# A recommender kernel: part of its first dot products to GpSimd, w8 folded between the first two poolings, x reloaded at other steps

## The diff under test

In the first two stages part 1 of the four parts of x is multiplied with both vectors by GpSimd, into memory of its own, and summed by ScalarE; VectorE does the other three parts, 42 dot products in place of 56, and reads the vector u from PSUM there. The masks, the constants and the sums for g move out of VectorE's opening, partly to GpSimd. w8's folding with w6 stands between the poolings of stages 0 and 1 and has banks of its own. The steps of `DOTS` and `HEAD` are new: stage 2 reaches to step 4 and its pooling to step 6, where it stood ahead of step 0. The slots of stage 1 are reloaded at step -13 and not at step 0, and a stage whose slots come free between steps 0 and 42 is reloaded one part every four steps and not four parts at once.

```diff
-    DOTS = [(-34, -27), (-27, -20), (-20, -4), (0, 18), (18, 34), (34, 50), (50, 60), (60, 70), (70, 80), (80, 92),
+    DOTS = [(-34, -27), (-27, -20), (-20, 4), (4, 20), (22, 46), (46, 55), (55, 64), (64, 73), (73, 82), (82, 92),
             (105, 119), (128, 142), (151, 165), (174, 188), (197, 211), (220, 234)]
...
+    HEADED, POOLED = 2, 1
+    ROWS = [[(t // T, t % T, hd) for t in range(TT) for hd in range(2) if s >= HEADED or t // T != POOLED]
+            for s in range(NS)]
...
-    HEAD = {0: (0, 2, 3, 3, 3, 6, 7, 7, 8, 0, 0, 0, 0), 1: (0, 1, 1, 2, 2, 6, 6, 6, 7, 7, 7, 7, 7)}
+    HEAD = {0: (0, 1, 3, 3, 3, 6, 7, 7, 8, 0, 0, 0, 0), 1: (0, 0, 0, 1, 1, 5, 5, 5, 5, 5, 8, 8, 9)}
...
-    W68 = -23
+    FOLD_MM, FOLD_OUT = DOTS[0][1] + 2, DOTS[1][1] - 1
+    SUMS = {0: DOTS[0][1] - 1, 1: DOTS[1][1] - 4}
+    G = DOTS[1][1]
+    FIRST_W7 = G + 2
...
-    def x_free(s):
-        return 0 if s == 1 else DOTS[s][1] + X_FREE
+    def x_load_step(n):
+        s, j = X_BEFORE[n] // PARTS, X_BEFORE[n] % PARTS
+        first = DOTS[s][1] + X_FREE
+        return first + 4 * j if 0 < first < SHIFT else first
...
-            for n in range(XSLOTS):
+            for n in range(HEADED * PARTS):
                 x_load(n)
             rows_in(w5sb[:, 0:NCH], w5[0:E, :], w_in)
...
+            for n in range(HEADED * PARTS, XSLOTS):
+                x_load(n)
...
+            pool.wait_ge(u_ready, 2)
+            for s in range(HEADED):
+                n = s * PARTS + POOLED
+                pool.wait_ge(x_in[X_SLOT[n]], 16 * X_COUNT[n])
+                for hd in range(2):
+                    if s >= 1:
+                        pool.wait_ge(head_sum, 2 * (s - 1) + hd + 1)
+                    nc.gpsimd.tensor_tensor(headed[:, hd], xring[:, X_SLOT[n]],
+                                            ubc[:, hd, 0:E].unsqueeze(1).to_broadcast([P, T, E]),
+                                            ALU.mult).then_inc(head_product, 1)
+            pool.wait_ge(v_in, 32)
+            nc.gpsimd.tensor_tensor(vp, vl, vr, ALU.mult).then_inc(g_ready, 1)
...
+            def head_sums(s):
+                for hd in range(2):
+                    act.wait_ge(head_product, 2 * s + hd + 1)
+                    for t in range(T):
+                        row, k = headed[:, hd, t], POOLED * T + t
+                        ins = nc.scalar.activation(row, row, ACT.Copy, accum_out=dots[s % 3][:, hd, k:k + 1])
+                    ins.then_inc(head_sum, 1)
...
             def exps(s):
-                act.wait_ge(dots_done, TT * (s + 1))
+                act.wait_ge(dots_done, PAIRS[s + 1])
+                if s < HEADED:
+                    act.wait_ge(head_sum, 2 * (s + 1))
```

More of the change, by code:

```diff
@@ L125, in rec_kernel @@
     TT = PARTS * T
-    XROWS = 2 * TT
     XSLOTS = 9
@@ L167, in rec_kernel @@
                NU * (n // BUFS) + LAST_USE[n % BUFS] < POS]
-    DOTS = [(-34, -27), (-27, -20), (-20, -4), (0, 18), (18, 34), (34, 50), (50, 60), (60, 70), (70, 80), (80, 92),
+    DOTS = [(-34, -27), (-27, -20), (-20, 4), (4, 20), (22, 46), (46, 55), (55, 64), (64, 73), (73, 82), (82, 92),
             (105, 119), (128, 142), (151, 165), (174, 188), (197, 211), (220, 234)]
     START = DOTS[0][0]
-    ROWS = [(t // T, t % T, hd) for t in range(TT) for hd in range(2)]
+    HEADED, POOLED = 2, 1
+    ROWS = [[(t // T, t % T, hd) for t in range(TT) for hd in range(2) if s >= HEADED or t // T != POOLED]
+            for s in range(NS)]
+    PAIRS = [sum(len(rows) // 2 for rows in ROWS[:s]) for s in range(NS + 1)]
     WIDE = 10
@@ L201, in ended, with by_step @@
         return [b for b in range(NBT) if END[b] - 1 + back == q]
-    def x_rows(s, q):
+    def by_step(n, s, q):
         a, z = DOTS[s]
-        return XROWS * min(max(q + 1 - a, 0), z - a) // (z - a)
+        return n * min(max(q + 1 - a, 0), z - a) // (z - a)
     LATER = 11
@@ L318, in rec_kernel @@
         vl, vr, vp = (scratch[:, k * NT * VC:(k + 1) * NT * VC] for k in range(3))
-        w8a, w6T = (scratch[:, 3 * NT * VC + k * NCH * E:3 * NT * VC + k * NCH * E + NCH * (E + k)].rearrange(
+        last = (WSLOTS - 1) * WCOLS
+        w8a, w6T = (scratch[:, last + k * NCH * E:last + k * NCH * E + NCH * (E + k)].rearrange(
             "p (c e) -> p c e", c=NCH) for k in range(2))
+        headed = lefts[:, 0:2 * T * E].rearrange("p (h t e) -> p h t e", h=2, t=T)
         A_ROWS, B_ROWS = P + 64, P + 96
@@ L331, in rec_kernel @@
         acc, pooled, side = bank[0:4], bank[4:6], bank[6:8]
+        ups = acc[2:4]
+        folds = (acc[0], acc[1], pooled[1])
         setup_in = sem("setup_in")
@@ L339, in rec_kernel @@
         u_ready = sem("u_ready")
+        head_product = sem("head_product")
+        head_sum = sem("head_sum")
+        fold_mm = sem("fold_mm")
+        fold_out = sem("fold_out")
         g_ready = sem("g_ready")
@@ L359, in rec_kernel @@
         h_ready = sem("h_ready")
-        h_rows = sem("h_rows")
         a_ready = sem("a_ready")
@@ L479, in _ @@
             sp.dma_start(w8b[:], w8[E:E + 2 * P, :].rearrange("(c p) n -> p c n", p=P)).then_inc(w_in, 16)
-            sp.wait_ge(vconsts, 7)
             sp.dma_start(wlast[64:64 + REST, :], w8[E + 2 * P:2 * E, :]).then_inc(w_in, 16)
@@ L489, in _ @@
                     s_load(1)
-                for n in [n for n in range(XSLOTS, NS * PARTS) if x_free(X_BEFORE[n] // PARTS) == q]:
+                for n in [n for n in range(XSLOTS, NS * PARTS) if x_load_step(n) == q]:
                     x_load(n)
@@ L517, in _ @@
                                          base=0, pattern=[[-1, P]], channel_multiplier=1))
+            pool.wait_ge(u_ready, 2)
[10 more added lines that the diff above has]
+            nc.gpsimd.tensor_tensor(vp, vl, vr, ALU.mult).then_inc(g_ready, 1)
+            step(nc.gpsimd.memset(lastone[:], 1.0))
+            step(nc.gpsimd.memset(lastone[:, 0:REST], 0.0))
+            step(nc.gpsimd.memset(wlast[32:64, :], 0.0))
+            step(nc.gpsimd.memset(hC[32:64], 1.0))
             def again(b, row, src, s):
@@ L585, in pool_rows @@
                     pe.wait_ge(pool_out, s - 1)
+                if s == 1:
+                    pe.wait_ge(fold_out, NCH)
                 pe.wait_ge(wts_done, 2 * (s + 1))
+                pe.wait_ge(vconsts, 5)
                 dst = pooled[s % 2]
@@ L597, in mix @@
             def mix(b):
+                pe.wait_ge(w_in, 16 * 12)
                 pe.wait_ge(side_ev, ops[0])
@@ L609, in fold_w8 @@
                 pe.wait_ge(w_in, 16 * 12)
-                pe.wait_ge(vconsts, 7)
-                for o, n in CHUNKS:
-                    dst = side_bank()
+                pe.wait_ge(consts, 6)
+                for (o, n), dst in zip(CHUNKS, folds):
                     if o + n == E:
@@ L618, in fold_w8 @@
                                        start=(c == 0 and n <= P and o + n <= E), stop=(c == NCH - 1))
-                    mm.then_inc(side_mm, 1)
+                    mm.then_inc(fold_mm, 1)
             def unit(p):
@@ L654, in _ @@
             pe.wait_ge(setup_in, 32)
-            pe.wait_ge(vconsts, 3)
+            pe.wait_ge(vconsts, 2)
             for hd in range(2):
-                pe.matmul(side[hd][:, 0:E + 1], w2bc[:, hd, :], w1T[:, hd, :],
+                pe.matmul(ups[hd][:, 0:E + 1], w2bc[:, hd, :], w1T[:, hd, :],
                           start=True, stop=True).then_inc(set_mm, 1)
             pe.wait_ge(consts, 2)
-            pe.wait_ge(u_ready, 2)
-            pe.wait_ge(vconsts, 6)
             for q in range(START, STOP):
@@ L667, in _ @@
                     pool_rows(s)
-                if q == W68:
+                if q == FOLD_MM:
                     fold_w8()
@@ L733, in features_out @@
                 src = side_bank()
-                act.wait_ge(h_rows, 1)
+                act.wait_ge(consts, 6)
                 hA = left_of("A", b)
@@ L745, in folded_out @@
             def folded_out():
-                act.wait_ge(vconsts, 7)
+                act.wait_ge(consts, 6)
                 for c, (_, n) in enumerate(CHUNKS):
-                    src = side_bank()
+                    act.wait_ge(fold_mm, c + 1)
                     dst = wlast[0:n + 1, :] if c == 2 else w68[:, c, :]
-                    cp(dst, src[0:n + 1 if c == 2 else n, 0:E]).then_inc(side_ev, 1)
+                    cp(dst, folds[c][0:n + 1 if c == 2 else n, 0:E]).then_inc(fold_out, 1)
             def f7_turned(b):
@@ L794, in sums @@
                 ins.then_inc(l_summed, 1)
+            act.wait_ge(u_ready, 2)
             act.dma_start(vl, vleft).then_inc(v_in, 16)
             act.dma_start(vr, vright).then_inc(v_in, 16)
-            act.wait_ge(u_ready, 2)
             for q in range(START, STOP):
                 for s in range(NS):
-                    for r in range((x_rows(s, q - 1) + 1) // 2, (x_rows(s, q) + 1) // 2):
+                    for r in range(by_step(TT, s, q - 1), by_step(TT, s, q)):
                         absolute(s, r)
```

(41 more changed lines are left out.)

## The program it belongs to

```python
def _attn_pool(x, mask, w_a, b_a, w_b):
    score = jnp.exp((x @ w_a + b_a) @ w_b)
    score = jnp.where(mask == 0, PAD, score)
    p = jax.nn.softmax(score, axis=1)
    return jnp.einsum('bne,bn->be', x, p[..., 0])
mask = jnp.sign(jnp.sum(jnp.abs(x), axis=2))[..., None]
q1 = _attn_pool(x, mask, w1, b1, w2)
q2 = _attn_pool(x, mask, w3, b3, w4)
h = jnp.concatenate([q1, q2], axis=1) @ w5 + b5
f6 = h @ w6 + b6
iu, ju = jnp.triu_indices(E, k=1)
g = (v @ v.T)[iu, ju]
cross = h[:, iu] * h[:, ju] * g           # 44,850 pairs for each user
f7 = cross @ w7 + b7
out8 = jnp.concatenate([f6, f7], axis=1) @ w8 + b8
return jnp.einsum('bu,bku->bk', out8, label_embedding)
```

## Where the time went without the edit

| what | before |
|---|---|
| median of 3 runs | 1808.92 us |
| profiled execution, its own time | 1805.83 us |
| span of its profile | 1803.7 us |
| TensorE busy | 1584.3 us (88%) |
| VectorE busy | 1431.6 us (79%) |
| ScalarE busy | 963.3 us (53%) |
| GpSimd busy | 117.1 us (6%) |
| DMA | 615.15 MB, mean 341 GB/s |
| chain that ended last | PE 75%, DMA 13%, DVE 6%, ACT 4% |
| of it, on single lines | w7 matmuls (L637) 67%, arrival of w7 10% |

### Its profile

One profiled execution on the slowest core, in us unless ns is written; L12 is line 12 of the kernel. 1 busy time (PEld: TensorE's weight loads), 2 busy tenths in 40 slices (PEclk: granted clock), 3 DMA queues, 4 the chain that ended last, 5 costly groups with the idle time before them and its releaser, 6 DMA issues.

```text
span 1803.7 us, 24829 instructions
## 1 busy us (share of the span) xinstructions
PE 1584.3 (88%) x6936; PEld 1150.9 (64%) x6936; DVE 1431.6 (79%) x5557; ACT 963.3 (53%) x2857; POOL 117.1 (6%) x87
## 2 busy tenths in 40 slices
PE   0668899999999999999999999999999999988500
PEld 0245577677777777777777777677777777765300
DVE  8878778795499899989988986667777667678855
ACT  4356677665464565556464733444444434433685
POOL 0000000000000000000000000000000000001475
PEclk9779999999999999999999999999999999999855
DMA  7397876767789999998999999999899989999997
GB/s 288 136 368 287 301 293 241 262 256 257 304 302 344 417 360 392 365 416 339 398 353 396 392 351 402 393 331 336 340 390 370 339 318 402 323 376 408 364 418 311
DMA packets 140670, 615.15 MB, mean 341 GB/s; under 512 B 17504, under 2 KB 44253, under 8 KB 110069
## 3 DMA queue, kind: packets, MB, share of 16 engines
q1 hardware_dynamic: 106181, 368.24, 53.5%
q10 hardware_dynamic: 32176, 242.32, 34.9%
q0 software_dynamic: 2176, 3.01, 0.5%
HBM read 609.70 MB, written 3.79 MB: 340 GB/s over the span
## 4 chain that ended last, share of the span: by engine, by line
PE 75%; DMA 13%; DVE 6%; ACT 4%; issue 1%; POOL 0%; ACTq 0%; SPq 0%; DVEq 0%; POOLq 0%
PE bank L637 67%; DMA wring<-in_w7p 10%; PE bank L590 4%; DMA stream<-in_label 3%; DVE junk L873 2%; ACT stream L793 2%; PE bank L603 2%; DVE stream L994 2%; ACT wring L782 1%; ACT absjunk L705 1%; DVE cring L973 1%; PE bank L650 1%; PE bank L579 0%; PE bank L617 0%; PE bank L651 0%
## 5 line engine op out<-in xcount | busy, mean ns | idle before, releaser
L637 PE MATMUL bank<-wring,cring 128*128 128x300 f32 (+1 forms) x5616 | 1447.6, 419 | 38.6 <-ACT wring L782 24.3
L637 PEld LDWEIGHTS bank<-wring,cring 128*128 128x128 f32 (+1 forms) x5616 | 1067.8, 191 | 400.9 <-issue 44.3
L782 ACT ACTIVATE wring<-wring,gcol 128x300 f32<-128x300 f32 x1403 | 644.8, 532 | 721.8 <-DMA wring<-in_w7p 421.9
L973 DVE TENSOR_TENSOR cring<-lefts,sring 128x1024 f32<-128x1024 f32 (+2 forms) x312 | 371.3, 1190 | 192.6 <-PE bank L637 192.1
L994 DVE SCALAR_TENSOR_TENSOR stream<-stream,out 128x300 f32<-128x300 f32 x1200 | 489.5, 463 | 0.0
L873 DVE SCALAR_TENSOR_TENSOR junk<-stream,ubc 128x300 bf16<-128x300 f32 x896 | 363.4, 462 | 19.5 <-DMA stream<-in_x 19.5
L705 ACT ACTIVATE absjunk<-stream 128x300 bf16<-128x300 f32 x448 | 196.0, 440 | 1.7 <-issue 0.5
L590 PE MATMUL bank<-stream,wts 128*32 128x300 f32 x896 | 67.2, 456 | 57.6 <-DVE small L915 57.6
L994 DVE SCALAR_TENSOR_TENSOR stream<-stream,bank 128x300 f32<-128x300 f32 x215 | 87.1, 460 | 36.5 <-DMA stream<-in_label 36.4
L994 DVE DVE_READ_ACCUMULATOR stream<-stream,out 128x1 f32 x1200 | 95.4, 80 | 0.0
L550 POOL TENSOR_TENSOR stream<-stream,out 128x1500 f32<-128x1500 f32 x25 | 84.0, 3358 | 96.3 <-DMA stream<-in_label 96.3
(11 more groups left out here) (72 smaller groups left out, 309.2 us busy)
## 6 DMA issues: line engine op xcount, KB each, us to landing
stream<-in_label SPq DMA_DIRECT2D x320, 750.0 KB, 9.3
wring<-in_w7p ACTq DMA_DIRECT2D x169, 1200.0 KB, 8.8
stream<-in_x SPq DMA_DIRECT2D x64, 1050.0 KB, 14.5
sring<-hrows SPq DMA_DIRECT2D x152, 256.0 KB
wring<-in_w7p ACTq DMA_DIRECT2D x14, 900.0 KB, 8.1
wring<-in_w7p ACTq DMA_DIRECT2D x13, 600.0 KB, 4.6
wring<-in_w7p ACTq DMA_DIRECT2D x8, 750.0 KB, 7.8
wring<-in_w7p ACTq DMA_DIRECT2D x5, 1050.0 KB, 7.2
```

The lines of the kernel that those rows point to most:

```text
L637: mm = pe.matmul(acc[b % 4][:, 0:E], cring[0:rows, p % CSLOTS, b % 2, j0 + j, :], w, start=(p == BEGIN[b] and j == 0), stop=(p == END[b] - ...
L782: ins = nc.scalar.activation(w, w, ACT.Copy, scale=gcol[:, t:t + 1])
L973: nc.vector.tensor_tensor(cut(cring, p % CSLOTS, j0), in0, cut(sring, nb % SSLOTS, j0), ALU.mult).then_inc(c_ready, 1)
```

## Measured

The edit saved 1.2% of the run time.

The changed kernel took 1789.87 us (median of 4 runs, 1787.83 to 1793.00) against 1808.68 us before: ratio 0.9883, 95% interval 0.9855 to 0.9911, or 18.8 us less. The forecast was 1776 us.

The account below looks back on a forecast made before the run. The prediction took the dot-product and pooling chain to bound the head, w7 loads at full DMA the stretch to step 42, and TensorE the rest. It summed 1809 - 24 - 9 + 2 = 1776 us, 1763 to 1794 in 8 of 10 cases.

Parts of the forecast that it names:

- minus 24 us for this part: Ahead of the first w7 matmul: unit 0 starts at 83 us in place of 107.4, minus 24 us.
- 16 us at the pooling of stage 1: Head: both stages end near 49 us, so stage 1's pooling comes at 54 us, 16 us earlier.
- 8 us behind h: From h at 73 us, unit 0 waits only for h's store and reload and ScalarE's stage 2 rows: 83 us.
- let ScalarE set the pace of stages 0 and 1: Head: ScalarE carries most, 18.5 us of sums a stage, so from 10.7 us both stages end near 49 us.
- GpSimd's products are hidden: Head: GpSimd's products take 4.7 us each, 19 us for four, hidden.
- Minus 9 us in the solo stretch: Up to step 42: 4.2 MB of x moved into idle DMA time and single reloads block w7 less, minus 9 us.
- Denser stages cost 2 us: Steps 46 to 82: denser dot products may cost 2 us.
- What is gained early stays gained: Behind step 42 TensorE is the limit, so an early gain is kept; no size of its own.
- The rival way: Solo stretch's end stays near 230 us; stage 2's work and denser stages cost 12 us: 1821 us; slower by over 0.5%: 0.03.

Follow-up runs that it names:

- the stages spread out: The changed kernel with stages 4 to 8 at (20, 34), (34, 50), (50, 60), (60, 70), (70, 80); 1786.39 us, ratio 0.9848 to the kernel before.
- GpSimd kept apart: The changed kernel with masks built before GpSimd's first product and its product for g after stage 0's weights; 1788.87 us, ratio 0.9890 to the kernel before.

## Looking back

### Why it got faster, and why by 19 us and not by 33

**The main cause.** The change is worth what it saves ahead of the first matmul with w7, which started at 81.5 us in place of 107.4 us, 25.9 us earlier. The traces divide this into three links. The pooling of stage 1 started 13.4 us earlier (56.6 us for 70.0). From there to the first piece of h passed 12.2 us in place of 17.4, 5.2 us less. From that piece to the first matmul with w7 passed 12.7 us in place of 20.1, 7.4 us less, since stage 2's pooling no longer stands between them and only the store and reload of h are waited for.

The forecast had minus 24 us for this part: 16 us at the pooling of stage 1, nothing from there to h, and 8 us behind h. The sum came out, but not link by link. The 5.2 us in the middle had no term, and they are the granted clock almost alone: that pooling took 4.7 us in place of 6.6 (clock 0.79 in place of 0.56), and the mixing matmuls for h 3.9 us in place of 7.0 (1.00 in place of 0.52). They made up for a first link that was 2.6 us short. That is luck, and it isn't the same in each execution: a variant whose program is the same up to step 20 ran the mixing matmuls in 6.5 us, had h 3.3 us later, stored and reloaded it in 7.7 us in place of 10.9, and began with w7 at 81.6 us all the same. The forecast also let ScalarE set the pace of stages 0 and 1; the exponentials of stage 1 started at 51.7 us, upon VectorE's last dot product.

**What each part is worth.** With one part undone at a time, the first matmul with w7 came at these times in place of 81.5 us: with stage 2's dot products and pooling back ahead of it at 92.5 us, 11.0 us later, of which 2.5 us are a lower granted clock; with all dot products of stages 0 and 1 on VectorE at 87.0 us, 5.5 us later; with ScalarE's copy of the folded w8 back ahead of its last sums at 87.0 us, 5.5 us later; with the old reload steps of x at 77.7 us, 3.8 us earlier. These don't add up to a division of the 25.9 us, as the parts share a chain and the clock and the store of h moved in each run. That the first dot product starts at 6.7 us and not at 13.3 wasn't tried alone. In the time itself the parts can hardly be told apart: the ratios to the kernel before lie from 0.985 to 0.993, with intervals that touch that of the changed kernel (0.9855 to 0.9911).

**"GpSimd's products are hidden" was wrong.** Four products of 4.6 and 3.9 us run beside VectorE, as forecast, but three operations of VectorE took 4.47, 1.63 and 2.16 us where they take 0.2 us alone, each to the end of a product of GpSimd. That is 7.7 us lost against 11 us of dot products taken off VectorE, and leaves 3.3 us. With those dot products back on VectorE, its last one and the pooling of stage 1 came 2.8 us later, which agrees. With the masks built before GpSimd's first product, and its product for g put off, the copy fell to 0.18 us and the two others followed the products that they now met. The dot products themselves stayed at 0.46 us. The Trainium skill, page "SBUF — State Buffer", says in section "Who interferes with whom" that a VectorE instruction in a 2-port mode, or one with two SBUF inputs while GpSimd's reads SBUF, contends with GpSimd, and in section "Summary: rules for kernel authors" that the second to issue fully blocks. The copy's 4.47 us within a product from 23.7 to 28.3 us agrees with that. The dot products, which here read u from PSUM and so have one SBUF input, were not held; that PSUM is the reason wasn't tried by a run.

**"Minus 9 us in the solo stretch" is the step that failed.** The stretch where w7 serves one tile of users went from 117.0 to 113.7 us, 3.3 us less. The forecast took 4.2 MB moved into idle time at 426 GB/s as 10 us, and single reloads as further help. With the old reload steps alone put back, the stretch took 117.6 us, so the reloads shorten it by 3.9 us; but it began 3.8 us earlier and ended at 195.3 us in place of 195.2, so at its end they were worth nothing. They filled the idle time (357 in place of 163 GB/s from 60 to 80 us), and there they slowed the store and the reload of h, which was then the last wait before the first unit. The DMA was full only at the beginning of the stretch: 426 GB/s in its first 17 us, 323 GB/s over the whole, so bytes taken out of it weren't time taken out. Besides, TensorE was busy for 101 of the 117 us, so that some 16 us could be had from any such saving.

**"Denser stages cost 2 us" was too low, and what cost more is half open.** Between units 42 and 92 the lead fell from 29.2 to 21.8 us, 7.4 us. Half of it is work only moved: the pooling of stage 4, 3.7 us, stood at step 36, ahead of unit 42, and now stands at step 48. With stages 4 to 8 at their old steps, or near them, unit 42 came 0.5 us later, although that pooling was ahead of it again, unit 92 came 3.1 us earlier, and the time was 1786.4 us. The stretch between the two was then 3.6 us shorter, which is that pooling and nothing else; the other 3.8 us over the kernel before remained. So the density of these stages isn't shown to cost anything; what the remaining half is, no run isolates.

**"What is gained early stays gained" held only in part.** At unit 132 the lead was 17.2 us. Four parts of x for a later stage are loaded close ahead of their use; VectorE waited for them 9.1 us in the changed kernel and 5.5 us before. The chain of waits of the changed kernel shows it:

```profile
560.95 0.47 SPq L436
561.47 18.33 DMA stream<-in_x
579.82 0.94 DVE junk L926 x5
```

The same four loads are issued at the same step in both programs, and the first of them took 18.3 us to land in place of 15.1. All six kernels with one part of the change altered lost 1.6 to 7.6 us between units 92 and 132; why the loads take longer was not isolated. Behind that, the profiled execution lost 5 us more by its last unit, while the medians differ by 18.8 us: that remainder is of the size by which executions of one kernel differ (1787.8 to 1793.0 us).

**The sum.** Minus 24, minus 9 and plus 2 were put down; they make 31 us less, or 1778 us, and not the 1776 us that was forecast. Measured at the units: minus 25.9, minus 3.3, plus 7.4, and plus 4.6 by unit 132, which makes 17.2 us less; the medians say 18.8. The rival way, in which the end of the solo stretch does not move, did not come about: it moved by 29.2 us, from 224.4 to 195.2 us.

### What to carry to other kernels

Before moving loads into a stretch where the DMA idles, look for the small stores and reloads that set the next start: here the moved loads cost there what they saved later. Work given to GpSimd isn't free for every VectorE operation that meets it, so put short copies and elementwise operations of the critical chain outside its long products. Dot products with one operand in PSUM were not held here. And when a start comes earlier, check each later load that is issued just ahead of its use, since such a wait gives part of it back. Before a step of a few us in one trace is put down to an edit, read the granted clock in its window.

### What the runs showed of the hardware

- A VectorE copy of 128x32, alone 0.18 us, took 4.47 us when issued 0.2 us into a GpSimd tensor_tensor of 128x2100; a tensor_scalar and a tensor_tensor were held in the same way. The three holds are there in the changed kernel and in all four variants that leave this part as it is, and none is there in the variant without GpSimd's four products. Within GpSimd's products a tensor_reduce (0.21 us), and dot products with one operand in PSUM (0.46 us), went on at their usual pace.
- GpSimd's products of 128x2100 came in pairs of 4.6 and 3.9 us, against 3.36 us for 128x1500: 4.7 us had been worked out by size.
- The same twelve mixing matmuls of h took 3.87 us at a granted clock of 1.00 (the level of 2.4 GHz) in the changed kernel, and 7.04, 6.33, 6.53 and 6.57 us in the kernel before, with stage 2 ahead, with the stages spread out and with GpSimd kept apart, where their windows have a clock of 0.52, 0.57, 0.56 and 0.55 (mostly the level of 1.2 GHz). Two of these programs are the same up to step 20, so the level at a given point of the head is not set by the program alone.
- The store and reload of h, transfers of small rows, took 2.5 us each in the middle (3.0 at most) where the DMA moved 163 GB/s from 60 to 80 us, and 4.0 us (6.6 at most) where it moved 357 GB/s.
